# One group of eight image pairs split into two groups of four, with new orders for all engines

### What does this kernel compute?

```python
h = patches(x) @ W.T + b                      # 64 images, 64 tokens, 768 -> 256
n = layernorm(h)
q, k, v = n @ W_qkv.T                         # 16 heads of 64
dots = q @ k.T * 256 ** -0.5                  # keep the 6 largest of 64 in each row
h += softmax(top6(dots)) @ relu(v) @ W_out.T + b_out
n = layernorm(h)
for t in range(64):                           # one step for each image
    f, i = sigmoid(n[t] @ wf.T + c @ uf.T + bf), sigmoid(n[t] @ wi.T + c @ ui.T + bi)
    c = f * c + i * tanh(n[t] @ wc.T + c @ uc.T + bc)
out = h + tanh(n @ wo.T + c @ uo.T + bo)
```

### Which lines change?

The row group of eight pairs (8 to 15) becomes two groups of four, so there are nine groups and the third projection, second norm and transpose are done once more, each for half the rows. The lists of all four engines and the order of the loads are replaced by others; the steps in them are the same otherwise. No function's body is changed. In the list of loads the token weights now stand ahead of the first patches, and the small operands (`small`) stand behind `own0` rather than behind `x15`; `prepare` on VectorE, which splits them, stands behind pair 7's embedding rather than pair 12's.

```diff
--- before.py
+++ after.py
@@
 FOLDS = tuple([(k, j, 512 // n) for k in range(2) for j in range(0, 8, 512 // n)] for n in Q_ROWS)
-ROW_GROUPS = (4, 4, 8, 4, 4, 4, 2, 2)
+ROW_GROUPS = (4, 4, 4, 4, 4, 4, 4, 2, 2)
 FIRST_OF = tuple(sum(ROW_GROUPS[:r]) for r in range(len(ROW_GROUPS)))
...
-LOADS = ("x0 tok0 tok1 x1 v0 x2 tokb x3 x4 v1 x5 x6 own0 x7 own1 q0 q1 k0 k1 own2 x8 out0 out1 x9 own3 own4 own5 own6 "
-         "ffn0 x10 own7 ffn1 own8 rec0 x11 x12 own9 own10 rec1 x13 x14 x15 small x16 own11 x17 x18 x19 own12 x20 x21 "
-         "x22 own13 own14 x23 x24 own15 own16 own17 x25 x26 own18 x27 own19 own20 own21 x28 x29 own22 own23 own24 "
-         "own25 own26 x30 own27 own28 x31 own29 own30 own31")
+LOADS = ("tok0 tok1 x0 x1 tokb x2 x3 v0 v1 x4 x5 q0 q1 k0 k1 x6 x7 own0 small x8 x9 own1 own2 own3 out0 x10 own4 out1 x11 "
+         "ffn0 ffn1 rec0 own5 own6 x12 rec1 x13 x14 x15 x16 own7 own8 x17 own9 own10 own11 own12 x18 x19 x20 x21 x22 x23 "
+         "x24 x25 own13 own14 own15 x26 own16 own17 own18 own19 own20 own21 own22 x27 x28 x29 own23 own24 own25 x30 x31 "
+         "own26 own27 own28 own29 own30 own31")
...
     "pe": (
...
-        "embed:0:0 embed:0:1 embed:0:2 embed:1:0 embed:1:1 embed:1:2 embed:2:0 embed:2:1 embed:2:2 turn:0 embed:3:0 "
...
-        "embed:20:2 start:15 recur:15 turn:9 embed:21:0 embed:21:1 embed:21:2 values:16:1 project:2:0 project:2:1 "
...
-        "embed:23:1 fold:4:1 gates:2 start:16 recur:16 embed:23:2 score:8 values:17:1 start:17 recur:17 score:9 "
...
-        "attend:28 outx:1 start:50 recur:50 attend:29 outx:2 start:51 attend:30 recur:51 attend:31 project:6:0 start:52 "
...
-        "recur:55 turn_own:7 gates:7 start:56 recur:56 outx:3 start:57 recur:57 start:58 recur:58 start:59 recur:59 "
-        "gates:8 start:60 recur:60 start:61 recur:61 start:62 recur:62 start:63 recur:63 state_out"
...
+        "embed:0:0 embed:0:1 embed:0:2 embed:1:0 embed:1:1 embed:1:2 embed:2:0 embed:2:1 embed:2:2 embed:3:0 embed:3:1 "
...
+        "embed:20:2 values:14:0 attend:11 turn_own:1 values:14:1 values:15:0 turn:8 start:4 recur:4 project:2:0 embed:21:0 "
+        "embed:21:1 embed:21:2 turnp:6 project:2:1 values:15:1 attend:12 start:5 lay:2 recur:5 values:16:0 embed:22:0 "
...
+        "recur:13 embed:25:0 values:19:0 turn:11 start:14 recur:14 embed:25:1 embed:25:2 turn_own:3 start:15 recur:15 "
+        "query:5:0 query:5:1 gates:2 start:16 recur:16 fold:5:0 embed:26:0 values:19:1 embed:26:1 embed:26:2 turnp:8 "
...
+        "attend:29 recur:48 values:31:1 attend:30 start:49 recur:49 project:7:0 attend:31 start:50 recur:50 project:7:1 "
+        "start:51 recur:51 lay:7 project:8:0 start:52 recur:52 project:8:1 start:53 recur:53 outx:1 lay:8 start:54 "
...
+        "recur:58 start:59 recur:59 gates:8 start:60 recur:60 start:61 recur:61 start:62 recur:62 start:63 recur:63 outx:3 "
+        "state_out"
...
     "dve": (
...
-        "weight:0 weight:1 weight:2 embed:0 spread:0 gather:0 embed:1 spread:1 gather:1 embed:2 spread:2 gather:2 "
...
-        "spread:11 weight:13 values:5:0 gather:11 fold:1:1:0 fold:1:1:1 embed:12 prepare lower:0 values:5:1 values:6:0 "
...
-        "update:15 turn:9 lower:16 embed:21 spread:21 gather:21 values:16:1 query:4:0 project:2 spread_own:2 gather_own:2 "
...
-        "update:58 lower:59 update:59 lower:60 update:60 lower:61 update:61 lower:62 update:62 lower:63 update:63 rows:0 "
-        "lower:64 rows:1"
...
+        "weight:0 weight:1 embed:0 spread:0 gather:0 embed:1 spread:1 gather:1 weight:2 embed:2 embed:3 spread:2 spread:3 "
...
+        "gather:6 values:1:1 embed:7 spread:7 prepare gather:7 values:2:0 fold:0:1:0 fold:0:1:1 embed:8 weight:8 score:0 "
...
+        "turnp:6 embed:21 values:15:1 project:2 sum:5 update:5 turnp:7 lower:6 values:16:0 spread:20 sum:6 spread_own:2 "
...
+        "update:63 lower:64 rows:0 rows:1 outx:3"
...
     "pool": (
...
-        "attend:3 split:14:0 split:14:1 split:14:2 split:15:0 split:15:1 bias:2 split:15:2 split:16:0 split:16:1 invert:6 "
...
-        "invert_own:2 split:25:0 split:25:1 split:25:2 split:26:0 split:26:1 invert:11 bias:8 split:26:2 bias:9 "
...
+        "attend:3 split:14:1 split:14:2 split:15:0 invert:5 invert:6 bias:2 split:15:1 split:15:2 bias:3 split:16:0 "
...
+        "split:23:2 scale:7 split:24:0 split:24:1 attend:12 split:24:2 attend:13 attend:14 attend:15 invert_own:2 "
...
```

### What did one profiled run look like?

One profiled execution on the slowest core, in us unless ns is written; L12 is line 12 of the kernel. 1 busy time (PEld: TensorE's weight loads), 2 busy tenths in 40 slices (PEclk: granted clock), 3 DMA queues, 4 the chain that ended last, 5 costly groups with the idle time before them and its releaser, 6 DMA issues.

```text
span 322.5 us, 13931 instructions; the slowest of 8 cores (318.5 to 322.5 us)
## 1 busy us (share of the span) xinstructions
PE 293.7 (91%) x5724; PEld 230.8 (72%) x5724; DVE 247.0 (77%) x819; ACT 192.0 (60%) x424; POOL 157.1 (49%) x312
## 2 busy tenths in 40 slices
PE   0869997997999999999999999999999999999862
PEld 0556767675787777678888888878786868788761
DVE  3465988999999788997578899978788687666334
ACT  3466797984578655785656587476547564361112
POOL 3398248889768421766835676335243213143000
PEclk9999999999999999999999999999999999995555
DMA  6958755361323000201330020100000000000001
GB/s 165 275 198 246 254 181 139 102 205 55 118 80 104 3 4 3 57 3 53 103 82 31 6 55 7 25 31 7 5 4 3 4 3 4 2 5 3 4 2 65
DMA packets 8579, 21.74 MB, mean 67 GB/s; under 512 B 1474, under 2 KB 2626, under 8 KB 8516
## 3 DMA queue, kind: packets, MB, share of 16 engines
q1 hardware_dynamic: 8228, 20.59, 21.3%
q10 hardware_dynamic: 288, 0.26, 0.2%
HBM read 19.80 MB, written 0.52 MB: 63 GB/s over the span
## 4 chain that ended last, share of the span: by engine, by line
PE 79%; DVE 9%; POOL 4%; DMA 3%; ACT 2%; issue 2%; SPq 1%; DVEq 0%; POOLq 0%; ACTq 0%
PE p_v L573 8%; PE p_gates L804 8%; PE p_v L576 8%; PE p_v L577 8%; PE p_gates L823 6%; PE p_embed L573 4%; PE p_embed L576 4%; PE p_embed L577 4%; PE p_wide L660 4%; DMA stage<-in_v_w 3%; POOL xs_lo L509 3%; PE p_attn L708 3%; PE p_wide L573 3%; PE p_wide L577 3%; PE p_wide L576 3%; PE p_turn L613 2%
## 5 line engine op out<-in xcount | busy, mean ns | idle before, releaser
L509 POOL TENSOR_TENSOR xs_lo<-xf,xs_hi 128x256 f16<-128x256 f32 x96 | 68.8, 740 | 37.5 <-ACT xs_hi L893 37.4
L573 PE MATMUL p_embed<-tokw_hi,xs_hi 128*128 128x256 f16 x168 | 46.6, 278 | 13.3 <-DVE tokw_lo L996 9.0
L913 ACT ACTIVATE vn_hi<-p_v 128x512 f16<-128x512 f32 x64 | 38.0, 596 | 31.6 <-PE p_v L577 31.3
L996 DVE SCALAR_TENSOR_TENSOR vn_lo<-p_v,vn_hi 128x512 f16<-128x512 f32 x64 | 43.5, 683 | 9.1 <-ACT vn_hi L913 8.5
L573 PE MATMUL p_v<-vw_hi,zt_hi 128*128 128x512 f16 x128 | 48.5, 379 | 0.0
L577 PE MATMUL p_v<-vw_hi,zt_lo 128*128 128x512 f16 x128 | 48.5, 379 | 0.0
L576 PE MATMUL p_v<-vw_lo,zt_hi 128*128 128x512 f16 x128 | 48.5, 379 | 0.0
L577 PE MATMUL p_embed<-tokw_hi,xs_lo 128*128 128x256 f16 x168 | 46.6, 278 | 0.0
L576 PE MATMUL p_embed<-tokw_lo,xs_hi 128*128 128x256 f16 x168 | 46.6, 278 | 0.0
L804 PEld LDWEIGHTS p_gates<-state_halves,recw_lo 128*128 128x128 f16 x768 | 32.2, 97 | 10.1 <-DVE state_halves L1140 5.2
L804 PE MATMUL p_gates<-state_halves,recw_lo 128*128 128x8 f16 x768 | 34.7, 167 | 4.1 <-DVE state_halves L1140 4.1
(11 more groups left out here) (154 smaller groups left out, 963.8 us busy)
## 6 DMA issues: line engine op xcount, KB each, us to landing
xf<-in_x SPq DMA_DIRECT2D x32, 384.0 KB, 3.6
stage<-in_v_w SPq DMA_DIRECT2D x2, 512.0 KB, 10.3
hown<-h SPq DMA_DIRECT2D x64, 8.0 KB
stage<-in_q_w SPq DMA_DIRECT2D x2, 512.0 KB, 6.8
stage<-in_k_w SPq DMA_DIRECT2D x2, 512.0 KB, 10.2
stage<-in_out_w SPq DMA_DIRECT2D x2, 512.0 KB, 11.0
stage<-in_ffn_w SPq DMA_DIRECT2D x2, 512.0 KB, 4.7
stage<-in_rec_w SPq DMA_DIRECT2D x2, 512.0 KB, 4.9
```

Of the source, the lines that this page charges most:

```text
L509: pool.tensor_tensor(xs[1][:, p % XS, cut], xf[:, p % XB, cut], xs[0][:, p % XS, cut], ALU.subtract)._wait_ge(x_hi, p + 1).then_inc(x_lo, 1)
L573: head = pe.matmul(o, sh, mh, start=start, stop=False, skip_group_check=skip)
L913: act.activation(vn[0][:, p % VB, 512 * hf:512 * hf + 512], p_v[hf][:, :], ACT.Relu)._wait_ge(v_done[hf], p + 1).then_inc(v_hi[hf], 1)
L996: return dve.scalar_tensor_tensor(out=o, in0=src, scalar=scale, in1=hi, op0=op, op1=ALU.subtract)
```

### How long did it take before?

| what | value |
|---|---|
| times of the kernel before, two runs | 324.0 and 342.42 us (median 333.21) |
| the profiled execution | 324.02 us; spans of the cores 318.5 to 322.5 us |
| TensorE matmul busy (slowest core) | 293.7 us, 91% of 322.5 us |
| TensorE weight load busy | 230.8 us, 72% |
| VectorE busy | 247.0 us, 77% |
| ScalarE busy | 192.0 us, 60% |
| GpSimd busy | 157.1 us, 49% |
| granted TensorE clock | full, then 0.5 in the last 4 of 40 slices |
| chain that ended last | TensorE 79%, VectorE 9%, GpSimd 4%, DMA 3% |
| GpSimd's costliest group | low halves of the patches, 128x256, 96 times, 740 ns each |

### Faster or slower?

The edit cost 0.62% of the run time.

The changed kernel took 326.32 us (median of 15 runs), the kernel before 324.13 us beside it; the ratio is 1.0062, 95% interval 1.0047 to 1.0078. In a second comparison it was 1.0066 (1.0048 to 1.0084). It is slower by 2.0 us, where 322 us, 2 us faster, was forecast: clear of the noise, though well inside 2%. In a few executions of both kernels a whole die runs some 20 us late (where such a die of the changed kernel was profiled, its clock stood at 0.81 of full from about 20 to 181 us); the comparisons leave these out.

The account below looks back on a forecast made before the run. The prediction took TensorE to bound the kernel, without a wait worth a row from 80 to about 285 us. Its terms, 324 - 4 + 2 + 1 - 1, gave 322 us, 80% between 315 and 329 us.

Parts of the forecast that it names:

- -4 us ahead of 80 us: Start to 80 us: about 3 us back from earlier bias preparation and 1 us from token weights loading first.
- +2 for bare steps: Tail: last attention product ahead of step 50, not behind step 51, leaves two more steps bare, 1 us extra each.
- +1 for the split: Split row group: its second projection and transposes cost up to 1 us more on TensorE.
- -1 for the last token product: Tail: the last token product now fills a wait behind step 63, -1 us.
- Nothing can be gained there: 80 to about 285 us: TensorE has no wait worth a row, so gains only ahead of 80 us and in the tail.
- About 3 us back ahead of 80 us, from the bias preparation: Ahead of 80 us: preparation leaves the chain, done some 40 us earlier where VectorE has slack; about 3 us back.
- 1 us from loading the token weights ahead of the first patches: Start of the kernel: token weights loading ahead of the first patches give 1 us back.
- The strongest way to the other side: Second half: crowded recurrence shows waits of 0.3 us in some 35 steps, 332 us; slower by over 2% had 0.13.
- the sign of the change: Whole kernel: 322 from 324 us, no clear change; faster by over 2% 0.17, within 2% 0.70, slower 0.13.

### Why was the prediction wrong?

The forecast was 322 us from 324, by -4 us ahead of 80 us, +2 for bare steps (steps of the recurrence that nothing else hides), +1 for the split and -1 for the last token product. Measured was 326.3 us, 2.0 us slower (ratio 1.0062).

**The main cause of the slower time** is twofold: waits of TensorE that the new orders put between 80 and 285 us, which eat what was gained ahead of 80 us, and a fall of the granted clock behind the two longest of them, which makes the loss. The waits are read from TensorE's lag: the time minus the work started by then, each matmul counted by its spacing in a stream without waits. The changed kernel is 3.7 us ahead at 80 us and 1 us ahead at 270 us; at 290 us nothing is left. A little under half of the new waits stands ahead of the recurrence: 0.3 us in 2 waits before, 1.8 us in 7 after. The new order reaches update 8 at 155 us (126 us before) and update 16 at 182 us (171 before), and catches up by putting updates 41 to 46 within 1.8 to 2.2 us of each other, as close as the bare steps of the tail (1.86 us). The rest, about 2 us, stands ahead of attention, values, scores, folds and gate biases, where it was 0.1 us.

Without the fall of the clock the kernel would be about 0.4 us slower, an estimate from the cores whose mean clock shows no early fall: 321.7 us on average against 321.3 us before. But on at least 4 cores of 10 the clock falls to half from about 275 to 279 us, as on no profiled core of the kernel before, and they need 12.1 instead of 10.6 us from update 46 to update 50. Such cores took 324.2 us, the others 321.7 us (about 1 us of the difference was there by update 8 already, in the one execution of this comparison that was profiled), and in each of the 19 executions of the two comparisons at least one core was among them: as the slowest of eight counts, every execution pays. With the waits near 265 to 275 us filled with twelve matmuls that nobody reads, no profiled core's clock fell early and the kernel took 324.9 us instead of 326.1 us on the same chip (1.0030 against 1.0066 of the kernel before). That shows at least 1.1 of the 2.0 us to be the early fall of the clock. It may be more: the idle matmuls take something themselves (filled cores 322.7 us on average, cores without the fall 321.7 us). The rest is read from traces, not shown by a run.

Point by point:

- *"Nothing can be gained there", between 80 and 285 us,* and so the forecast put what could be lost there at nothing. This is the step that failed. A busy share of 100% hid waits of 0.1 to 0.2 us, and two of 0.4 and 0.6 us came near 270 and 275 us. TensorE's lag grew by 3.2 us from 80 to 270 us before and by 6.0 us in the changed kernel, and by 2.0 instead of 1.0 us from there to 290 us; that ate the whole early gain. The fall of the clock came on top.
- *About 3 us back ahead of 80 us, from the bias preparation.* The size was right in all (3.7 us at 80 us, with the loss at the start in it); the reason holds for a part. TensorE's wait for the biases, 1.7 us on the slowest core before, is gone; the preparation moved from 74 to 42 us, 31 us earlier and not 40. The rest comes from the other places of loads and steps. With that move alone in the old orders the kernel took 1.0101 of the kernel before: the wait for the biases was gone, but the first scores waited 3.8 us for the folded keys, and with that wait the clock fell to half on six of eight cores.
- *1 us from loading the token weights ahead of the first patches.* Wrong in sign: the first matmul came at 11.3 us instead of 8.9 us (medians of the cores), since the split of the patches, which had been hidden behind the weights' load, now comes last. With the patches loaded first again and the new orders kept, it came at 12.3 us (on another chip): the new order of ScalarE, which splits both weights first, is a part of it.
- *Two more bare steps at 1 us each, less 1 us for the last token product.* From the last attention product to the end it took 3.4 us longer: on cores without an early fall that product was done 3.0 us earlier (285.3 against 288.3 us, medians of the profiles), yet update 63 came at the same 314.3 us and the end 0.4 us later. Being done earlier isn't all progress, since two steps now stand behind it, each 0.9 us of TensorE by the forecast's own count; without these 1.8 us, 1.6 us are left where the forecast had 1. About 1 us of it is the two steps, and 0.5 us the product behind step 63, which doesn't fit into its wait: from update 63 to the end it is 7.5 us instead of 7.0. The chains of core 2, before and then after (start, length, what), show why:

```profile
314.67 0.33 PE p_gates L823 x12
...
315.75 0.19 DVE state_rows_hi L1150
315.94 0.05 issue
315.98 1.48 PE p_wide L836 x6
```

```profile
314.39 0.32 PE p_gates L824 x12
314.71 0.23 PE p_wide L791
314.94 0.21 PE p_wide L574
...
316.01 0.21 PE p_wide L578
316.22 1.24 PE p_wide L837 x6
```

  The wait is 1.0 us and the product at half clock takes 1.5 us, so the last product of the state starts 1.5 us after the last step's matmuls instead of 1.0.
- *Up to 1 us for the split.* TensorE's own work grew by 0.3 us. Where the two groups' steps stand close together it would cost more: with the split alone, placed by hand in the old orders, the kernel took 1.0106 of the kernel before, with about 3 us lost between 158 and 182 us. What the split costs in the new orders in waits, no run shows.
- *The strongest way to the other side*, a recurrence crowded into the second half at 0.3 us in some 35 steps, named the right kind of loss with a price of 10 us. Its waits grew by 1.5 us and those of other steps by about 2 us; the clock, which it left out, added at least 1.1 us.

That 326.3 us lies inside the stated 315 to 329 us is the width of the range: the forecast had the sign of the change wrong.

### What carries over to other kernels?

On an engine that a profile shows as busy all the time, sum its work by the spacing of back-to-back instructions and compare that with the clock on the wall at a few places: this finds gains and losses that idle time doesn't. When new orders gain something early, look at the dense stretch behind it before counting the gain: here 2.8 of 3.7 us went in waits of 0.05 to 0.6 us, ahead of a serial chain that had been put off and had to catch up, and ahead of other steps as well. And where waits come close together, look at the granted clock of every core: what four cores in ten suffer, the slowest of eight had in every execution compared.

### What did the runs show of the hardware?

- The granted clock fell to half for 3.4 us in the middle of dense work, after some 12 us in which TensorE was idle for 0.9 us by the profile's count (3.88, 3.72 and 3.52 of 4 us busy). Another core of the same execution, with 4.00, 3.72 and 3.53 of 4 us busy, kept it. In this execution the four cores that fell were 1 us later than the others at update 8; in another, two cores as late kept their clock, so what decides it stays open. Such an early fall costs about 1.5 us between updates 46 and 50 (12.1 instead of 10.6 us).
- Filling waits with matmuls whose result is dropped can make a kernel faster: 326.06 to 324.92 us.
- In a wait of TensorE of 3.3 to 3.8 us near 50 us, or within 1.2 us behind it, the clock fell to half on six of eight cores, for 3.4 to 6.9 us, and on two it stayed (the kernel before with the bias preparation moved alone).
- On one chip, where the kernel before took 326.4 us instead of 324.1 us, the clock also stood at a third level, here core 6 of the filled kernel, columns as in the earlier trace rows:

```profile
24.00:34.00 10.00, 9.98 (x60) 6.17 (x59) 8.68 (x10) 9.60 (x14) 7.64 (x11) 0.81 0.62 190
```

  The Trainium skill, TensorE: Matmul & The Clock Gate, Part 1, tells of a limiter that takes a whole die to 13/16 of the clock (0.81) once three of its cores run dense matmuls, and advises to count on that in all-core kernels. The level agrees. But in the first profiles of the kernel before and of the changed one, with all eight cores at the same dense work, the clock was 1.00 from 17 to 275 us; so whether it comes depends on more than the number of cores at work, and one chip showed it in these stretches where another didn't.
